# Local attention beside a routing descent: the descent's logarithm as one ScalarE activation, and the first unit's V parts in three PSUM banks

## The chip, the cores and the metric

One Trainium2 chip, one core. The metric is the device time of one execution in microseconds, the median of several runs. The engines are named as in the profile: PE (TensorE), with PEld for its weight loads, DVE (VectorE), ACT (ScalarE), POOL (GpSimd) and SP (SyncE), which issues the DMAs here.

## The reference, cut to what matters

The whole reference is a two-layer model in float32: attention with a relative bias, a mixture of eight experts, then a layer with local attention plus routed attention, and a feed-forward layer with quantised operands. The change touches the second layer's attention alone. That layer computes, from the same normalised `x` of 2 x 1024 tokens by 128:

```python
def _light_attn(...):       # 8 heads of 64, windows of 64 with one neighbour on either side
    q, k, v = split(layernorm(x) @ qkv_w)
    attn = softmax(where(valid, q @ k.T * 64 ** -0.5, -max))
    return (attn @ v) @ out_w

def _coor_descent(s, k):    # 20 rounds, for each of 4 rows of 1024 scores
    logk, b, a, cur = log(k), -s, 0, 4.0
    for _ in range(20):
        a = cur * (logk - logsumexp((s + b) / cur))
        b = -relu(s + a)
        cur = max(cur * 0.7, 0.03)
    return exp((s + a + b) / cur)
```

The scores that the descent returns decide which 128 tokens of each batch go to the routed attention (a top-128 of each row). Each round needs an exponential of 4 x 1024 numbers, their sum for each row, and the logarithm of that sum.

## The kernel before, in words

The program is a sequence of stages, each a block in which every engine runs its own list of instructions; semaphores join them, and the order within an engine is the order in which the code calls it. The change lies in `window_attention` (from line 748), the stage that runs local attention and, woven into it by hand, the descent (class `Route`, whose buffers are named `R.…` in the code and `cd_…` in the trace).

**Local attention.** 8 units, each one pair of heads of one batch. A unit has four projection products of 128 x 512 (`project`, two for q, two for k; L890), four V parts (`project_v`, two 128-token blocks each, three in the last; L898), and four steps of two query tiles. So there are 32 steps `s`. A step goes round the engines: `qk` on PE (L876) writes scores; `mask_max` on DVE (L978) adds the mask and finds the row maximum, four times 128 x 256; `exponent` on ACT (L1070), four times; `invert` on DVE (L987); the scaling on POOL (L858); `turn_probs` on PE (L910), eight transposes; `copy_turned` on ACT (L1079), 128 x 1024; `pv` on PE (L926); `store` on DVE (L994). The main loop on each engine runs ahead by `LOOK` = 3 steps for scores and `AHEAD` = 2 for exponents. One projection and one V part of the next unit are done in each step and copied out of PSUM by ACT (`copy_projection`, L1088 and L1090; `copy_v`, L1096). The projections of later units share one PSUM bank `proj`, the V parts one bank `v_ps`, so each product waits until the one before is copied.

**The descent.** The 4 x 1024 scores lie as 128 x 32 in `R.s`. Round `n` is: ACT's `exponentials(n)` (L1103) writes the exponentials and their sum for each partition; PE's `sum_exponentials(n)` (L934) adds the partitions of a row and spreads the sum, 128 x 1, into `sum_ps`; DVE's `descend(n)` takes the logarithm with `add_scaled_log` (L1206 to L1219), a series of 14 small instructions on 128 x 1 (line L1218 runs three times) in which most wait for the one before through the semaphore `R.chain` (`link`), and then makes the next `w` (L1016 to L1023), 128 x 32. Rounds 0 to 3 (`EARLY` = 4) come before the first step, between the projections and V parts of the first unit; rounds 4 to 19 come one in each step of `DESCENT`, which is steps 0 to 15. From step 17 on DVE has one round of the top-128 in each step instead (`choose8`, L1031 and L1034).

ACT runs `Exp` and `Copy` only in this stage of the kernel before. Where a function is not in the table set that ACT holds, the built program has an `ACT_TABLE_LOAD` ahead of it.

Of the kernel before, what the change touches and what calls it, by code (L numbers as in the profile page):

```python
# [17 lines left out]
I32 = mybir.dt.int32  # L18
# [42 lines left out]
class Beside:  # L61
# [9 lines left out]
    def tensor(self, pe):  # L71
        pass
# [685 lines left out]
def window_attention(nc, S):  # L758
# [35 lines left out]
    with ExitStack() as held:  # L794
# [24 lines left out]
        def weights(which, pair):  # L819
            lo = which * L1_HEADS * DH + pair * P  # L820
            return W[:, lo:lo + P]

        def product(u, n):
            return FIRST_PROJ[n] if u == 0 else proj[:, :]

        @block.sync
        def _(sp):
# [36 lines left out]
        def _(pe):  # L864
# [16 lines left out]
            def project(u, n):  # L881
                which, half = PARTS[n]
                pair, b = u // BATCH, u % BATCH
                if n == 0 and u == 0:
                    pe.wait_ge(R.qkv_in, 48)
                    pe.wait_ge(R.edges_zeroed, 2 * BATCH)
                if u > 0:
                    pe.wait_ge(proj_copied, PROJ * u + n)
                lo = PAD + half * BANK
                pe.matmul(product(u, n), weights(which, pair), S.XLT[:, b, lo:lo + BANK],  # L890
                          start=True, stop=True).then_inc(projected, 1)

            def project_v(u, part):
                pair, b = u // BATCH, u % BATCH
                if NV * u + part > 0:
                    pe.wait_ge(v_copied, NV * u + part)
                for n, kb in enumerate(V_PARTS[part]):
                    last = pe.matmul(v_ps[:, n * P:(n + 1) * P], S.XLT[:, b, kb * P:(kb + 1) * P], weights(2, pair),  # L898
                                     start=True, stop=True)
                last.then_inc(v_ready, 1)  # L900

# [46 lines left out]
            for n in range(LOOK):  # L948
                project(1, n)
            for s in range(LOOK):  # L950
                qk(s)
            for s in range(STEPS):
                u, tp = s // TP, s % TP
                turn_probs(s)
                if PROJ + s + LOOK < PROJ * UNITS:
                    project((PROJ + s + LOOK) // PROJ, (s + LOOK) % PROJ)
                if u + 1 < UNITS:
                    project_v(u + 1, tp)
                if s in DESCENT:
                    sum_exponentials(DESCENT[s])  # L960
                if s + LOOK < STEPS:
                    qk(s + LOOK)
                pv(s)

        @block.vector
        def _(dve):
# [37 lines left out]
            def start_descent():  # L1004
                dve.wait_ge(R.hops, R.S_IN)
                dve.tensor_reduce(R.smax4[:, :], R.s4[:, :], AX.X, ALU.max).then_inc(R.max_reduced, 1)

                link(dve.memset(R.m[:, :], 0.0))
                dve.memset(R.w[:, :], 0.0).then_inc(R.shifted, 1)
                dve.wait_ge(R.max_spread, 1)  # L1010
                link(dve.tensor_copy(R.smax[:, :], sum_ps[:, 0:1]))

            def descend(n):

                temp = R.temps[n]
                dve.tensor_scalar(R.c[:, :], R.m[:, :], -1.0, temp * R.LOGK, ALU.mult, ALU.add)  # L1016
                dve.wait_ge(R.summed, n + 1)
                add_scaled_log(dve, link, R.log, R.a[:, :], sum_ps[:, 0:1], -temp, R.c[:, :])
                if n + 2 < len(R.temps):
                    dve.tensor_scalar(R.relu[:, :], R.s[:, :], R.a[:, :], 0.0, ALU.add, ALU.max)  # L1020

                    link(dve.scalar_tensor_tensor(R.m[:, :], R.a[:, :], -1.0, R.smax[:, :], ALU.mult, ALU.min))
                    dve.scalar_tensor_tensor(R.w[:, :], R.s[:, :], R.m[:, :], R.relu[:, :], ALU.subtract,  # L1023
                                             ALU.subtract).then_inc(R.shifted, 1)
                else:
                    dve.tensor_scalar(R.w[:, :], R.s[:, :], R.a[:, :], 0.0, ALU.add, ALU.min).then_inc(R.shifted, 1)

            def choose8(n):

# [32 lines left out]
        def _(act):  # L1062
# [30 lines left out]
            def copy_v(u, part):  # L1093
                act.wait_ge(v_ready, NV * u + part + 1)
                kbs = V_PARTS[part]
                act.activation(v[:, u % BATCH, kbs[0]:kbs[-1] + 1, :].rearrange("p a b -> p (a b)"),  # L1096
                               v_ps[:, 0:len(kbs) * P], ACT.Copy).then_inc(v_copied, 1)

            def exponentials(n):

# [3 lines left out]
                else:  # L1104
                    act.activation(R.e[:, :], R.w[:, :], ACT.Exp, scale=1.0 / R.temps[n]).then_inc(R.scored, 1)

            for n in range(PROJ):
                if n % 2 == 0:
                    exponentials(n // 2)
                copy_projection(0, n)  # L1110
            for part in range(NV):
                if part % 2 == 0:
                    exponentials(2 + part // 2)
                copy_v(0, part)
            for n in range(LOOK):
                copy_projection(1, n)
            for s in range(AHEAD):
                exponent(s)
            for s in range(STEPS):
                u, tp = s // TP, s % TP  # L1120
                if s in DESCENT:
                    exponentials(DESCENT[s])
                elif s == len(DESCENT):
                    exponentials(len(R.temps) - 1)
                copy_turned(s)
                if s + AHEAD < STEPS:
                    exponent(s + AHEAD)
                if PROJ + s + LOOK < PROJ * UNITS:
                    copy_projection((PROJ + s + LOOK) // PROJ, (s + LOOK) % PROJ)
                if u + 1 < UNITS:  # L1130
                    copy_v(u + 1, tp)
# [23 lines left out]
class Route:  # L1155
# [12 lines left out]
    def __init__(self, nc, held):  # L1168
# [6 lines left out]
        self.hops, self.chain = sem("route_hops"), sem("route_chain")  # L1175
        self.own_ready, self.max_reduced, self.max_spread = sem("own4_ready"), sem("row_max"), sem("row_max_spread")
        self.shifted, self.expd, self.summed, self.scored = sem("cd_shifted"), sem("cd_exp"), sem("cd_summed"), sem("cd_scored")
        self.chosen8 = sem("route_chosen8")

        def tensor(name, *shape):  # L1180
# [5 lines left out]
        self.a, self.m, self.c = tensor("cd_a", P, 1), tensor("cd_m", P, 1), tensor("cd_c", P, 1)  # L1186
        self.relu, self.w, self.e = tensor("cd_relu", P, self.SUB), tensor("cd_w", P, self.SUB), tensor("cd_e", P, self.SUB)
        self.part, self.log = tensor("cd_part", P, 1), tensor("cd_log", P, 8)
# [8 lines left out]
def add_scaled_log(dve, link, work, dst, value, factor, base):  # L1197

    k, m, above, below, v, v2, series = [work[:, n:n + 1] for n in range(7)]
    bits = value.bitcast(I32)
    link(dve.tensor_scalar(m.bitcast(I32), bits, 0x007FFFFF, 0x3F800000, ALU.bitwise_and, ALU.bitwise_or))  # L1206
    dve.tensor_scalar(above, m, math.sqrt(2.0), None, ALU.add)
    link(dve.tensor_scalar(below, m, math.sqrt(2.0), 2.0 * factor, ALU.subtract, ALU.mult))
    link(dve.reciprocal(m, above))
    dve.tensor_scalar(k.bitcast(I32), bits, 23, None, ALU.logical_shift_right)  # L1210
    link(dve.tensor_tensor(v, below, m, ALU.mult))
    dve.tensor_scalar(k, k.bitcast(I32), -126.5, factor * math.log(2.0), ALU.add, ALU.mult)
    link(dve.tensor_tensor(v2, v, v, ALU.mult))
    unit = (2.0 * factor) ** 2
    dve.tensor_tensor(k, k, base, ALU.add)
    link(dve.tensor_scalar(series, v2, 1.0 / (9.0 * unit ** 4), 1.0 / (7.0 * unit ** 3), ALU.mult, ALU.add))
    for n in (5, 3, 1):
        link(dve.tensor_scalar(series, series, v2, 1.0 / (n * unit ** ((n - 1) // 2)), ALU.mult, ALU.add))  # L1218
    link(dve.scalar_tensor_tensor(dst, series, v, k, ALU.mult, ALU.add))  # L1219


class RouteScores(Beside):
# [942 lines left out]
```

## Time and profile before

| what | value |
|---|---|
| median of 3 runs | 1434.6 us (1432.03 to 1435.5) |
| profiled execution, its own time | 1436.0 us |
| its span in the trace | 1434.1 us |
| mean granted PE clock | 0.918 |
| busy in the span: PE, DVE, ACT, POOL | 88%, 66%, 48%, 41% |
| the changed stage in the trace | about 998 to 1207 us |

A time in the trace is counted from the span's start. "Idle before, <-releaser" is how long the engine had nothing to do ahead of an instruction, and whose semaphore ended it. [...]

### The profile page before, as it was taken

Reading aid. Unit: us, or ns where it says so; the run is one execution under the profiler, and the core shown is the slowest. Engines: PE = TensorE matmul, PEld = TensorE weight load, DVE = VectorE, ACT = ScalarE, POOL = GpSimd, SP = SyncE. Lnnn points to the kernel's source line nnn. Section 1 sums busy time; section 2 is a strip of 40 time slices with the busy share of each in tenths; the row PEclk is TensorE's granted clock in tenths of the full one; section 3 lists DMA queues with packets and bytes.
Section 4 is the critical chain, followed back from the end, with each engine's and each line's share of the span. In section 5 each row is a group of like instructions: output and inputs, shape, how many; then the busy total and the mean of one; then the engine's idle time right before and its main releaser. Section 6 shows DMA issues by size and latency. Waiting matters only on the chain. (4 is left out here: it accounts for less than half of the span.)

```text
span 1434.1 us, 22238 instructions
## 1 busy us (share of the span) xinstructions
PE 1264.3 (88%) x7549; PEld 781.0 (54%) x7549; DVE 948.5 (66%) x2407; ACT 693.5 (48%) x1302; POOL 593.0 (41%) x344
## 2 busy tenths in 40 slices
PE   5999999999999999999994999995588886966565
PEld 2455555555555555555553666652366665844444
DVE  4777677677767767767773444446489887264796
ACT  3766666666666666666661222222277773002221
POOL 1766666666666666666670000001023332020143
PEclk9999999999999999999997899996699997575697
DMA  5333535335353353533331000001000001010000
GB/s 170 76 97 100 150 98 151 97 91 149 97 152 98 93 151 96 150 96 94 93 99 40 23 23 23 22 0 32 0 1 2 3 2 27 19 45 0 0 8 22
DMA packets 106382, 96.42 MB, mean 67 GB/s; under 512 B 22556, under 2 KB 103392, under 8 KB 106224
## 3 DMA queue, kind: packets, MB, share of 16 engines
q1 hardware_dynamic: 106274, 95.05, 24.7%
q8 instruction: 59, 0.97, 0.3%
q14 instruction: 49, 0.40, 0.1%
HBM read 26.64 MB, written 1.23 MB: 19 GB/s over the span
## 5 line engine op out<-in xcount | busy, mean ns | idle before, releaser
L529 POOL TENSOR_TENSOR probs<-probs,row_inv 128x1024 f32<-128x1024 f32 x256 | 479.7, 1895 | 235.2 <-DVE row_inv L470 235.2
L465 DVE CUSTOM_DVE_ANT_0 probs<-scores,bias_table 128x1024 f32<-128x1024 f32 x256 | 303.3, 1222 | 192.8 <-PE scores L347 185.8
L538 ACT ACTIVATE probs<-probs,neg_max 128x1024 f32<-128x1024 f32 x256 | 293.5, 1148 | 250.4 <-DVE neg_max L465 250.4
L423 PE MATMUL out_ps<-probsT,v 128*64 128x256 f32 x2048 | 252.2, 389 | 10.2 <-issue 6.1
L347 PE MATMUL scores<-kT,qT 64*128 64x512 f32 x1024 | 254.4, 615 | 4.5 <-DVE neg_max L465 4.5
L423 PEld LDWEIGHTS out_ps<-probsT,v 128*64 128x64 f32 x2048 | 139.0, 138 | 160.1 <-issue 101.8
L478 DVE STREAM_TRANSPOSE flat<-probs 128x1024 f32<-128x1024 f32 x128 | 158.1, 1235 | 3.7 <-DMA probsT<-flat 2.1
L347 PEld LDWEIGHTS scores<-kT,qT 64*128 64x128 f32 x1024 | 88.1, 186 | 120.0 <-issue 104.1
L405 PE MATMUL turned<-ident,probs 128*128 128x128 f32 x1024 | 139.9, 280 | 1.6 <-POOL probs L529 1.6
L405 PEld LDWEIGHTS turned<-ident,probs 128*128 128x128 f32 x1024 | 109.7, 141 | 53.0 <-issue 46.2
L546 ACT ACTIVATE probsT<-turned 128x1024 f32<-128x1024 f32 x128 | 128.3, 1002 | 2.0 <-PE turned L405 2.0
L647 PE MATMUL hidden_ps<-XT,w 128*128 128x512 f32 x256 | 118.2, 605 | 0.7 <-DVE hidden L730 0.7
L858 POOL TENSOR_TENSOR l_probs_n<-l_probs,l_inv 128x1024 f32<-128x1024 f32 x32 | 60.6, 1895 | 137.4 <-DVE l_inv L987 137.4
L684 ACT ACTIVATE silu<-hidden_ps 128x512 f32<-128x512 f32 x64 | 38.2, 597 | 128.9 <-PE hidden_ps L647 128.9
L1259 POOL MEMSET XLT<- 128x64 f32 x4 | 0.4, 152 | 232.7 <-POOLq L150 232.7
L730 DVE TENSOR_TENSOR hidden<-silu,hidden_ps 128x512 f32<-128x512 f32 x64 | 44.0, 688 | 68.8 <-ACT silu L684 68.7
L647 PEld LDWEIGHTS hidden_ps<-XT,w 128*128 128x128 f32 x256 | 47.2, 195 | 48.6 <-issue 47.1
L658 PEld LDWEIGHTS y_ps<-w2s,hidden 128*128 128x128 f32 x512 | 60.7, 192 | 18.6 <-DVE hidden L730 18.1
L2012 POOL TENSOR_TENSOR f_rounded_y<-f_rounded_y,f_magic 128x704 f32<-128x704 f32 (+1 forms) x12 | 18.5, 1540 | 116.1 <-DVE f_rounded_y L1747 116.1
L1070 ACT ACTIVATE l_probs<-l_neg,l_neg_max 128x256 f32<-128x256 f32 x128 | 63.3, 496 | 6.4 <-DVE l_neg_max L978 4.4
L658 PE MATMUL y_ps<-w2s,hidden 128*128 128x128 f32 x512 | 62.6, 275 | 1.4 <-DVE hidden L730 1.4
L372 PE MATMUL proj<-XT,w_qkv 128*128 128x512 f32 x120 | 61.4, 594 | 0.0
(272 smaller groups left out, 1621.5 us busy)
## 6 DMA issues: line engine op xcount, KB each, us to landing
probsT<-flat SPq DMA_DIRECT2D x1024, 64.0 KB, 2.0
bias_table<-bias_vec SPq DMA_DIRECT2D x16, 960.0 KB, 7.3
w<-in_L_ffn_w SPq DMA_DIRECT2D x16, 128.0 KB, 2.1
X<-in_L_attn_x SPq DMA_DIRECT2D x2, 512.0 KB, 5.4
w_qkv<-in_L_attn_Wkv SPq DMA_DIRECT2D x16, 64.0 KB, 2.1
w2s<-in_L_ffn_w SPq DMA_DIRECT2D x8, 128.0 KB, 2.2
slot_rows<-rank_dram SPq DMA_DIRECT2D x2, 512.0 KB
out<-X SPq DMA_DIRECT2D x4, 256.0 KB, 2.3
```

The costliest lines, as they stand in the source:

```text
L347: last = pe.matmul(scores[:, h, half * BANK:(half + 1) * BANK], qT[h * DH:(h + 1) * DH, b, t * P:(t + 1) * P], kT[h * DH:(h + 1) * DH, b, ...
L372: pe.matmul(product(u, n), W[:, parity, which, :], tokens, start=True, stop=True).then_inc(projected, 1)
L405: last = pe.transpose(turned[:, kb * P:(kb + 1) * P], probs[:, m % RING, 0, kb * P:(kb + 1) * P], S.ident[:, :])
L423: last = pe.matmul(out_ps[h * DH:(h + 1) * DH, cols], v[:, b, kb, h * DH:(h + 1) * DH], rhs, start=kb == 0, stop=kb == KB - 1)
L465: dve.tensor_tensor_reduce(probs[:, m % RING, h, :], scores[:, h, :], table[:, parity, h, t * P:t * P + SEQ], -1.0, 3e38, ALU.add, ALU.min ...
L478: dve.transpose(flat[:, G % FLAT_RING, s, :, :].rearrange("p q (k j) -> p q k j", j=BLOCK), probs[:, m % RING, 1, :].rearrange("p (k q j) ...
L529: pool.tensor_tensor(probs[:, m % RING, h, :], probs[:, m % RING, h, :], inv[:, m % RING, h:h + 1].broadcast_to([P, SEQ]), ALU.mult).then_ ...
L538: act.activation(probs[:, m % RING, h, :], probs[:, m % RING, h, :], ACT.Exp, bias=neg_max[:, m % RING, h:h + 1], scale=-1.0, accum_out=su ...
L546: act.activation(probsT0[:, G % GROUP_RING, :, s * P:(s + 1) * P], turned[:, :].rearrange("p (a b) -> p a b", b=P), ACT.Copy).then_inc(tur ...
L647: last = pe.matmul(hidden_ps[:, half, n, :], w13[:, parity, n, half * P:(half + 1) * P], S.XT[:, c * BANK:(c + 1) * BANK], start=True, sto ...
L658: last = pe.matmul(y_ps[:, j % 2, t * P:(t + 1) * P], hidden[:, j % 2, half, t * P:(t + 1) * P], w2s[:, parity, half, :], start=half == 0, ...
L1070: ins = act.activation(probs[:, s % RING, h, t, :], neg[:, s % RING, h, t, :], ACT.Exp, bias=neg_max[:, s % RING, h, t:t + 1], scale=-1.0, ...
```

## The change

It does five things, and leaves the rest of the program alone.

- The logarithm is one ACT activation, `logarithm(n)`, which reads `sum_ps` and writes `R.log` (128 x 1). `add_scaled_log` is gone. `descend` keeps the level as its negative (`neg_a`) and has four DVE instructions where it had 18: `neg_a` from the logarithm, `m`, `w`, and the next `c`.
- ACT's list is `exponentials`, `logarithm`, `exponentials`, … with the copies between. In a step: logarithm of round 4 + `s`, `copy_turned`, exponentials of round 5 + `s`, the four exponents, the two copies.
- The sum on PE moves from behind the V part of its step to the step's start.
- Ahead of the first step the sums stand one product earlier, and the first unit's V parts go to the banks `v_ps`, `proj`, `out_ps`, `v_ps` and no longer all to `v_ps`; the second unit's projections wait for the second V part's copy.
- `qk(0)` comes right behind the fourth sum and the second unit's projections stand between the first scores, and ACT's copies of them between the first exponents.

```diff
+        FIRST_V = [v_ps, proj, out_ps, v_ps]
...
-            pe.wait_ge(R.chain, 2)
-            for n in range(PROJ):
+            pe.wait_ge(R.chain, 1)
+            project(0, 0)
+            sum_exponentials(0)
+            for n in range(1, 3):
                 project(0, n)
-                if n % 2 == 1:
-                    sum_exponentials(n // 2)
-            for part in range(NV):
+            sum_exponentials(1)
+            project(0, 3)
+            for part in range(2):
                 project_v(0, part)
-                if part % 2 == 1:
-                    sum_exponentials(2 + part // 2)
-            for n in range(LOOK):
-                project(1, n)
+            sum_exponentials(2)
+            for part in range(2, NV):
+                project_v(0, part)
+            project(1, 0)
+            sum_exponentials(3)
             for s in range(LOOK):
                 qk(s)
+                if s + 1 < LOOK:
+                    project(1, s + 1)
             for s in range(STEPS):
                 u, tp = s // TP, s % TP
+                if s in DESCENT:
+                    sum_exponentials(DESCENT[s])
                 turn_probs(s)
...
-                if s in DESCENT:
-                    sum_exponentials(DESCENT[s])
...
             def descend(n):
-                temp = R.temps[n]
-                dve.tensor_scalar(R.c[:, :], R.m[:, :], -1.0, temp * R.LOGK, ALU.mult, ALU.add)
-                dve.wait_ge(R.summed, n + 1)
-                add_scaled_log(dve, link, R.log, R.a[:, :], sum_ps[:, 0:1], -temp, R.c[:, :])
+                dve.wait_ge(R.logged, n + 1)
+                if n > 0:
+                    dve.wait_ge(R.chain, links[0])
+                link(dve.scalar_tensor_tensor(R.neg_a[:, :], R.log[:, :], R.temps[n], R.c[:, :], ALU.mult, ALU.add))
                 if n + 2 < len(R.temps):
-                    dve.tensor_scalar(R.relu[:, :], R.s[:, :], R.a[:, :], 0.0, ALU.add, ALU.max)
-                    link(dve.scalar_tensor_tensor(R.m[:, :], R.a[:, :], -1.0, R.smax[:, :], ALU.mult, ALU.min))
-                    dve.scalar_tensor_tensor(R.w[:, :], R.s[:, :], R.m[:, :], R.relu[:, :], ALU.subtract,
-                                             ALU.subtract).then_inc(R.shifted, 1)
+                    link(dve.tensor_scalar(R.m[:, :], R.neg_a[:, :], R.smax[:, :], None, ALU.min))
+                    dve.tensor_scalar(R.w[:, :], R.s[:, :], R.neg_a[:, :], R.m[:, :], ALU.min,
+                                      ALU.subtract).then_inc(R.shifted, 1)
+                    dve.tensor_scalar(R.c[:, :], R.m[:, :], -R.temps[n + 1] * R.LOGK, None, ALU.add).then_inc(R.chain, 1)
+                    links[0] += 1
...
+            def logarithm(n):
+                act.wait_ge(R.summed, n + 1)
+                act.activation(R.log[:, :], sum_ps[:, 0:1], ACT.Ln).then_inc(R.logged, 1)
...
             for s in range(STEPS):
                 u, tp = s // TP, s % TP
                 if s in DESCENT:
-                    exponentials(DESCENT[s])
-                elif s == len(DESCENT):
-                    exponentials(len(R.temps) - 1)
+                    logarithm(DESCENT[s])
                 copy_turned(s)
+                if s in DESCENT:
+                    exponentials(DESCENT[s] + 1)
                 if s + AHEAD < STEPS:
                     exponent(s + AHEAD)
```

**The order on ACT in two steps of the descent.** Before (line numbers of the kernel before; `l_probsT<-l_turned_ps` is `copy_turned`, `l_probs,l_sums` the exponents, `cd_e` the exponentials of the descent):

```order
L1103 ACTIVATE cd_e,cd_part<-cd_w 128x32
L1079 ACTIVATE l_probsT<-l_turned_ps 128x1024
L1070 ACTIVATE l_probs,l_sums<-l_neg,l_neg_max 128x256 x4
L1090 ACTIVATE l_kT<-l_proj 128x512
L1096 ACTIVATE l_v<-l_v_ps 128x256
```

And of the change, one step (its own line numbers; `cd_log<-cd_sum_ps` is the logarithm):

```order
L1123 ACT_TABLE_LOAD
L1123 ACTIVATE cd_log<-cd_sum_ps 128x1
L1093 ACTIVATE l_probsT<-l_turned_ps 128x1024
L1117 ACT_TABLE_LOAD
L1117 ACTIVATE cd_e,cd_part<-cd_w 128x32
L1084 ACTIVATE l_probs,l_sums<-l_neg,l_neg_max 128x256 x4
L1104 ACTIVATE l_kT<-l_proj 128x512
L1110 ACTIVATE l_v<-l_v_ps 128x256
```

The step has one activation more, and a table load ahead of the logarithm and another ahead of the exponentials. The whole program has 51 such loads, and had 11.

**The order on PE ahead of the first step.** Before (`l_scores`, `l_turned_ps` and `l_proj` from `XLT,light_qkv` are projections, `l_v_ps` the V parts, `cd_sum_ps` the sums):

```order
L938 MATMUL cd_sum_ps<-smax,own 128x1
L890 MATMUL l_scores<-XLT,light_qkv 128x512 x2
L934 MATMUL cd_sum_ps<-cd_part,same_row 128x1
L890 MATMUL l_turned_ps<-XLT,light_qkv 128x512 x2
L934 MATMUL cd_sum_ps<-cd_part,same_row 128x1
L898 MATMUL l_v_ps<-light_qkv,XLT 128x128 x4
L934 MATMUL cd_sum_ps<-cd_part,same_row 128x1
L898 MATMUL l_v_ps<-light_qkv,XLT 128x128 x5
L934 MATMUL cd_sum_ps<-cd_part,same_row 128x1
L890 MATMUL l_proj<-XLT,light_qkv 128x512 x3
L876 MATMUL l_scores<-l_kT,l_qT 128x256 x12
```

And of the change:

```order
L897 MATMUL l_scores<-XLT,light_qkv 128x512
L943 MATMUL cd_sum_ps<-cd_part,same_row 128x1
L897 MATMUL l_scores<-XLT,light_qkv 128x512
L897 MATMUL l_turned_ps<-XLT,light_qkv 128x512
L943 MATMUL cd_sum_ps<-cd_part,same_row 128x1
L897 MATMUL l_turned_ps<-XLT,light_qkv 128x512
L907 MATMUL l_v_ps<-light_qkv,XLT 128x128 x2
L907 MATMUL l_proj<-light_qkv,XLT 128x128 x2
L943 MATMUL cd_sum_ps<-cd_part,same_row 128x1
L907 MATMUL l_out_ps<-light_qkv,XLT 128x128 x2
L907 MATMUL l_v_ps<-light_qkv,XLT 128x128 x3
L897 MATMUL l_proj<-XLT,light_qkv 128x512
```

The first sum stands behind one projection where it stood behind two, and the V parts are in three banks; the fourth sum and the first scores follow these rows.

## Rows read from the trace of the kernel before

**Rows 1.** Busy times of stretches: us, PE, PEld, DVE, ACT, POOL, granted clock, DMA, GB/s.

```profile
998.36:1040.39 42.03, 24.60 (x75) 13.84 (x76) 16.89 (x103) 12.30 (x38) 6.68 (x11) 0.65 0.00 1
1040.39:1129.60 89.21, 79.06 (x652) 58.67 (x651) 80.84 (x436) 65.14 (x208) 28.42 (x15) 0.99 0.01 1
1129.60:1207.00 77.40, 61.57 (x551) 46.41 (x549) 66.20 (x192) 51.79 (x150) 28.43 (x15) 0.97 0.01 2
```

**Rows 2.** Timeline of ACT through one descent step: start, duration, instruction, [idle before].

```profile
1060.86 0.47 ACT L1096 ACTIVATE l_v<-l_v_ps 128x384 f32<-128x384 f32 x1
...
1062.61 0.23 ACT L1103 ACTIVATE cd_e<-cd_w 128x32 f32<-128x32 f32 x1 [1.29 <-DVE cd_w L1023]
...
1062.84 1.00 ACT L1079 ACTIVATE l_probsT<-l_turned_ps 128x1024 f32<-128x1024 f32 x1
...
1063.99 0.51 ACT L1070 ACTIVATE l_probs<-l_neg,l_neg_max 128x256 f32<-128x256 f32 x1
...
1065.98 0.57 ACT L1090 ACTIVATE l_kT<-l_proj 128x512 f32<-128x512 f32 x1
...
1066.45 0.36 ACT L1096 ACTIVATE l_v<-l_v_ps 128x256 f32<-128x256 f32 x1
...
1068.21 0.23 ACT L1103 ACTIVATE cd_e<-cd_w 128x32 f32<-128x32 f32 x1 [1.40 <-DVE cd_w L1023]
```

**Rows 3.** Waits on ACT from 1062 to 1124: us in total, times, longest.

```profile
ACT cd_e L1103 <- DVE cd_w L1023: 15.1, 11, 1.4
```

**Rows 4.** Timeline of DVE in the same step: first and last of the descent, the next mask.

```profile
1064.27 0.15 DVE L1016 TENSOR_SCALAR cd_c<-cd_m 128x1 f32<-128x1 f32 x1
...
1067.33 0.22 DVE L1219 SCALAR_TENSOR_TENSOR cd_a<-cd_log 128x1 f32<-128x1 f32 x1
...
1067.93 0.25 DVE L1023 SCALAR_TENSOR_TENSOR cd_w<-s,cd_m,cd_relu 128x32 f32<-128x32 f32 x1
...
1068.10 0.42 DVE L978 CUSTOM_DVE_ANT_0 l_neg<-l_scores,l_masks 128x256 f32<-128x256 f32 x1
```

**Rows 5.** Table loads and their neighbours on ACT, in two other stages.

```profile
31.12 0.60 ACT L561 ACTIVATE v<-turned 128x512 f32<-128x512 f32 x1 [0.30 <-PE turned L381]
31.73 1.28 ACT L538 ACT_TABLE_LOAD   x1
...
971.22 1.28 ACT L202 ACT_TABLE_LOAD   x1 [4.27 <-PEq L595]
...
972.65 0.20 ACT L202 ACTIVATE ln_std<-ln_var 128x4 f32<-128x4 f32 x1
```

**Rows 6.** Timeline ahead of the first step, and `copy_turned` of steps 0 and 15.

```profile
1002.32 0.60 ACT L1088 ACTIVATE l_qT<-l_scores 128x512 f32<-128x512 f32 x1 [2.18 <-PE l_scores L890]
...
1018.60 2.05 PE L890 MATMUL l_proj<-XLT,light_qkv 128*128 128x512 f32 x2
...
1026.11 1.97 PE L876 MATMUL l_scores<-l_kT,l_qT 64*128 64x256 f32 x8
...
1028.23 0.42 DVE L978 CUSTOM_DVE_ANT_0 l_neg<-l_scores,l_masks 128x256 f32<-128x256 f32 x1 [6.45 <-PE l_scores L876]
...
1038.39 1.97 PE L910 MATMUL l_turned_ps<-ident,l_probs_n 128*128 128x128 f32 x8 [3.75 <-POOL l_probs_n L858]
...
1040.39 1.02 ACT L1079 ACTIVATE l_probsT<-l_turned_ps 128x1024 f32<-128x1024 f32 x1 [5.56 <-PE l_turned_ps L910]
...
1124.44 1.00 ACT L1079 ACTIVATE l_probsT<-l_turned_ps 128x1024 f32<-128x1024 f32 x1
```

**Rows 7.** Busy times of single steps: one of the descent, two of the choices.

```profile
1062.84:1068.44 5.60, 4.87 (x41) 3.57 (x40) 5.22 (x31) 4.06 (x15) 1.90 (x1) 1.00 0.01 3
...
1188.19:1193.01 4.82, 3.21 (x32) 2.32 (x32) 4.51 (x15) 2.98 (x9) 1.90 (x1) 1.00 0.00 0
1193.01:1198.58 5.57, 3.69 (x24) 2.99 (x24) 5.12 (x9) 2.98 (x10) 2.84 (x2) 0.69 0.00 0
```

**Rows 8.** PE's transposes of one step at full clock, from the timeline.

```profile
1066.10 1.09 PE L910 MATMUL l_turned_ps<-ident,l_probs_n 128*128 128x128 f32 x8
```

More of the change, by code:

```diff
@@ L821, in weights, with v_product @@
             return W[:, lo:lo + P]
+        FIRST_V = [v_ps, proj, out_ps, v_ps]
         def product(u, n):
             return FIRST_PROJ[n] if u == 0 else proj[:, :]
+        def v_product(u, part):
+            return FIRST_V[part] if u == 0 else v_ps
         @block.sync
@@ L888, in project @@
                     pe.wait_ge(proj_copied, PROJ * u + n)
+                if u == 1 and n == 0:
+                    pe.wait_ge(v_copied, 2)
                 lo = PAD + half * BANK
@@ L894, in project_v @@
                 pair, b = u // BATCH, u % BATCH
-                if NV * u + part > 0:
+                if u > 0:
                     pe.wait_ge(v_copied, NV * u + part)
+                elif part == NV - 1:
+                    pe.wait_ge(v_copied, 1)
                 for n, kb in enumerate(V_PARTS[part]):
-                    last = pe.matmul(v_ps[:, n * P:(n + 1) * P], S.XLT[:, b, kb * P:(kb + 1) * P], weights(2, pair),
+                    last = pe.matmul(v_product(u, part)[:, n * P:(n + 1) * P], S.XLT[:, b, kb * P:(kb + 1) * P], weights(2, pair),
                                      start=True, stop=True)
@@ L1006, in start_descent @@
                 dve.tensor_reduce(R.smax4[:, :], R.s4[:, :], AX.X, ALU.max).then_inc(R.max_reduced, 1)
-                link(dve.memset(R.m[:, :], 0.0))
+                dve.memset(R.c[:, :], -R.temps[0] * R.LOGK)
                 dve.memset(R.w[:, :], 0.0).then_inc(R.shifted, 1)
@@ L1096, in copy_v @@
                 act.activation(v[:, u % BATCH, kbs[0]:kbs[-1] + 1, :].rearrange("p a b -> p (a b)"),
-                               v_ps[:, 0:len(kbs) * P], ACT.Copy).then_inc(v_copied, 1)
+                               v_product(u, part)[:, 0:len(kbs) * P], ACT.Copy).then_inc(v_copied, 1)
             def exponentials(n):
@@ L1105, in exponentials @@
                     act.activation(R.e[:, :], R.w[:, :], ACT.Exp, scale=1.0 / R.temps[n]).then_inc(R.scored, 1)
+            def logarithm(n):
+                act.wait_ge(R.summed, n + 1)
+                act.activation(R.log[:, :], sum_ps[:, 0:1], ACT.Ln).then_inc(R.logged, 1)
+            exponentials(0)
             for n in range(PROJ):
+                copy_projection(0, n)
                 if n % 2 == 0:
[L1109 to L1113, printed above, removed]
-                copy_v(0, part)
-            for n in range(LOOK):
+                    logarithm(n // 2)
+                else:
+                    exponentials(n // 2 + 1)
+            for part in range(2):
+                copy_v(0, part)
+            logarithm(2)
+            copy_v(0, 2)
+            exponentials(3)
+            copy_v(0, 3)
+            copy_projection(1, 0)
+            logarithm(3)
+            for n in range(1, LOOK):
                 copy_projection(1, n)
-            for s in range(AHEAD):
-                exponent(s)
+                exponent(n - 1)
+            exponentials(EARLY)
             for s in range(STEPS):
@@ L1177, in __init__ @@
         self.shifted, self.expd, self.summed, self.scored = sem("cd_shifted"), sem("cd_exp"), sem("cd_summed"), sem("cd_scored")
+        self.logged = sem("cd_logged")
         self.chosen8 = sem("route_chosen8")
@@ L1185, in __init__ @@
         self.smax4, self.smax = tensor("smax4", self.ROWS, 1), tensor("smax", P, 1)
-        self.a, self.m, self.c = tensor("cd_a", P, 1), tensor("cd_m", P, 1), tensor("cd_c", P, 1)
-        self.relu, self.w, self.e = tensor("cd_relu", P, self.SUB), tensor("cd_w", P, self.SUB), tensor("cd_e", P, self.SUB)
-        self.part, self.log = tensor("cd_part", P, 1), tensor("cd_log", P, 8)
+        self.neg_a, self.m, self.c = tensor("cd_neg_a", P, 1), tensor("cd_m", P, 1), tensor("cd_c", P, 1)
+        self.w, self.e = tensor("cd_w", P, self.SUB), tensor("cd_e", P, self.SUB)
+        self.part, self.log = tensor("cd_part", P, 1), tensor("cd_log", P, 1)
         self.score4, self.left = tensor("score4", self.ROWS, SEQ), tensor("left4", self.ROWS, 2, SEQ)
@@ L1194, in __init__ @@
         self.edges_zeroed = sem("light_edges_zeroed")
[L1197 to L1219, printed above, removed]
 class RouteScores(Beside):
```

2 lines of the change are left out of this document (1 added, 1 removed).

## The prediction

> **What bounds the kernel now.** I read the busy times by stretch first. The changed stage falls into three: 42.0 us ahead of the first `copy_turned`, where no engine is busy for much more than half the time; 89.2 us with one descent round in each step, where DVE is busy for 80.8; and 77.4 us with the choices [rows 1]. Then one step of the middle stretch on ACT: the step repeats after 5.60 us (1062.61 to 1068.21) and ends with ACT idle for 1.40, released by DVE's `w` [rows 2]. The waits say that this is the rule: from 1062 to 1124 ACT waited 11 times for that `w` and for nothing else, 15.1 us in all [rows 3]. On DVE in the same step, the descent runs from 1064.27 to the next mask at 1068.10, so 3.83 of the 5.60 us [rows 4], and DVE is busy for 5.22 of them [rows 7]. So DVE decides the middle stretch, with the descent as the larger part of its step, and ACT has 1.40 us to spare in each step. The stretch ahead is a chain: sum, logarithm on DVE, exponentials, sum.
>
> **What the change takes off DVE.** Of the 18 small instructions of a round four stay. Their like is the tail of the old round, four instructions from 1067.33 to 1068.10, so I take 0.8 us [rows 4]. DVE's step falls from 5.60 to 5.60 - 3.83 + 0.8 = 2.6 us. DVE no longer decides; the question is who does.
>
> **What it puts on ACT.** ACT's own work in a step before, from start to start [rows 2]: exponentials 0.23, `copy_turned` 1.00, four exponents 1.99 (1063.99 to 1065.98), projection copy 0.47, V copy 0.36. That is 4.05, and 4.08 on average with the larger V part, 0.47, in one step of four. The rest of 5.60 is the 1.40 of idling and 0.15 ahead of the exponents. The change adds the logarithm: 128 x 1, whose nearest row is a 128 x 4 activation of 0.20 us [rows 5]. And it adds two table loads, since the built order has one ahead of the logarithm and one ahead of the next exponentials. A load takes 1.28 us in both rows [rows 5]. What stands around a load: the first began 0.01 us after the instruction before it ended, and the next activation behind the second began 0.15 us after the load ended (971.22 + 1.28 = 972.50, then 972.65), itself partly a wait for DVE. So the gap is between 0 and 0.16 us for each load, and I take 0.10. ACT's step becomes 4.08 + 0.20 + 2 x 1.28 + 2 x 0.10 = 7.05 us, with bounds of 6.85 and 7.15.
>
> Does anything in the round add to that? Behind the logarithm DVE needs 0.8 us for `w`, while ACT does `copy_turned` (1.00) and the load (1.28): covered. The exponentials end some 2.6 us into ACT's step and the next logarithm comes some 4.2 us later, with the exponents, copies and a load between; in that time PE needs only the sum, which now stands at the head of its step, and then the eight transposes that the next `copy_turned` waits for, 1.09 us [rows 8]. Covered too, by over 2 us. Behind the waiting sum on PE are transposes, projection, V part and scores, which are one to two steps ahead of their users. PE has 4.87 us of work in a step [rows 7], POOL 1.90. So ACT is the bound at 7.05 us, where DVE was at 5.60.
>
> From `copy_turned` of step 0 to that of step 15 is 84.05 us before [rows 6], 15 steps of 5.60. After it is 15 x 7.05 = 105.75, so **+21.7 us**. From step 15 to 16 ACT needs one load, which takes the place of the idle time: +0.1.
>
> **Ahead of the first step.** Here the DVE series was on the chain four times, and the change replaces it by the logarithm and loads, and lets ACT do copies in the gaps. ACT's first copy starts at 1002.32 as before, since it waits for the first projection [rows 6]. From there ACT's queue is nearly without waits up to the fourth logarithm: five projection copies of 0.60, V copies of 3 x 0.36 and 0.47, three exponentials of 0.23, four logarithms of 0.20, and seven loads of 1.28 with 0.10 each: 3.0 + 1.55 + 0.7 + 0.8 + 9.66 = 15.7 us, so it ends at 1018.0. The 0.8 us of DVE follow, then the first mask at 1018.8; its scores, now right behind the fourth sum, are there by then. Before it was 1028.23: 9.4 us earlier. From the first mask to `copy_turned` of step 0 it was 12.16 us (1040.39 - 1028.23). Between the second and third scores now stands a projection on PE, up to 2.05 us [rows 6] beside a mask (four of 0.42 that overlap, some 1.4), so 0.65 late. Net **-8.7 us**. The bounds: PE's work here ran at a granted clock of 0.65 on average [rows 1]; if the change let it run at 2.4 GHz, the scores and transposes of 1.97 each [rows 6] would take some 1.1, as [rows 8], and some 3 us more would go, -12; if ACT meets a wait of some 0.4 us for a slow projection at each of its copies, -6.
>
> The other edits cost nothing: the V parts' banks and the moved sum only take away waits on PE, which ACT's queue covers; the second unit's wait for two V copies is met when it comes. If ACT's loads were not there, the next cover would be PE's 4.87 us. The choices (77.4 us) have no logarithm and so no loads; they begin with ACT ahead by the same distance as now, and I take them as unchanged.
>
> **The sum.** +21.7 + 0.1 - 8.7 = +13.1 us on the profiled execution's 1436.0, which is 1449.1. That execution was 1.4 above the median of 1434.6, so I predict **1447.7** for the median. The low end is 15 x (6.85 - 5.60) - 12 = +6.8, so 1441; the high end 15 x (7.15 - 5.60) - 6 = +17.3, and 0.3 us more in each step, 4.5 in all, where PE's clock drops now and then: 1457. About 0.3%, or 4.3 us, is what a measurement can tell from no change.
>
> **The rivals.**
> *Faster: no switching in the steps.* If the chip kept one table for both functions, the 40 added loads would be gone. ACT's step would be 4.28, PE would decide with some 4.9 [rows 7], and the steps would give 15 x (5.60 - 4.9) = 10.5 us, the stretch ahead 8.7 + 7 x 1.38 = 18.4: 1434.6 - 28.9 = 1406. For a load of price x in place of 1.28 the sum is 15 x (2x - 1.12) - 8.7 - 7 x (1.28 - x), zero at x = 0.93 us; below that the change is faster. Against it: both loads in the rows take 1.28, and the built order has 51 loads for 11. [...] Chance 0.05.
>
> *Slower still: a switch costs more than its load.* Were each switch to take a second 1.28 us of ACT, a step would be 9.4 and the stretch ahead 7 x 1.28 longer: 15 x 3.8 + 0.3 = +57, so 1492. Against it are the 0.01 us before one load and the 0.15 behind the other [rows 5]. [...] Chance 0.04.
>
> [...] So a drop now and then, inside the range; lasting: 0.05.
>
> *The loss and the gain nearly cancel.* Steps at the low bound of 6.85 and a stretch ahead that gains 15 or more: up to +4, 1438. Chance 0.06.
>
> **How the numbers follow.** The forecast has 0.80, and its own bounds make the range, 1441 to 1457; the four rivals are left out with 0.20. Faster is the first rival, 0.05; within 0.3% the last, 0.06; slower the rest, 0.89.
>
> **What would show it.** Right: 51 table loads in the profile, of 1.28 us; ACT's busy time some 55 us up (40 loads and 20 logarithms) and hardly an idle on ACT in the steps; `copy_turned` every 7.0 us for steps 0 to 15; the first mask near 1019; DVE's waits in the steps put down to ACT's logarithm. Wrong: steps of 5 us or less (no loads, or cheap ones), of over 9 (a drain, or PE at 0.50), or a first mask later than 1023.

## The result, and the profile after

| | before | after |
|---|---|---|
| median | 1434.37 us (1430.41 to 1437.23, 8 runs) | 1439.13 us (1438.56 to 1441.68, 8 runs) |
| profiled execution, its span | 1436.0, 1434.1 us | 1438.6, 1436.7 us |

The ratio is 1.0045, with a 95% interval of 1.0029 to 1.0061: slower by 4.8 us, where 13 were forecast. The time is 1.9 us below the low end of the range.

The page of the kernel after, busy time of each engine with its share of the span and its instructions:

```profile
PE 1260.1 (88%) x7549; PEld 775.3 (54%) x7549; DVE 902.8 (63%) x2127; ACT 746.3 (52%) x1362; POOL 592.1 (41%) x344
```

Of the 51 table loads 41 lie in the changed stage, 40 more than in the kernel before. Here they are as the group view gives them (count, us in all, mean ns): ahead of the logarithms, of the descent's exponentials, of the first exponents, and of the last round's exponentials:

```profile
L1123 ACT ACT_TABLE_LOAD x20 | 25.7, 1283 | 0.4
L1117 ACT ACT_TABLE_LOAD x19 | 24.4, 1283 | 0.6 <-PEq L150 0.3
...
L1084 ACT ACT_TABLE_LOAD x1 | 1.3, 1283 | 0.0
L1119 ACT ACT_TABLE_LOAD x1 | 1.3, 1283 | 0.0
```

The three stretches that answer to [rows 1], with the same columns (the granted clock is the share of PE's full speed; the records of every trace here have two values of it, 1.00 and 0.50, and a number between is their mean over the stretch):

```profile
998.36:1031.00 32.64, 22.34 (x86) 13.48 (x88) 11.05 (x50) 26.48 (x57) 5.98 (x11) 0.79 0.00 1
1031.00:1134.00 103.00, 78.68 (x640) 55.73 (x636) 41.61 (x216) 102.13 (x246) 28.41 (x15) 1.00 0.01 1
1134.00:1207.00 73.00, 59.96 (x536) 44.89 (x536) 60.44 (x178) 52.32 (x153) 28.42 (x15) 1.00 0.01 2
```

In the middle stretch ACT is busy for 102.13 of 103.00 us, where DVE had 80.84 of 89.21: the bound has gone from DVE to ACT, as forecast. One step of ACT there, which answers to [rows 2] (the accumulator reads and three of the four exponents are left out):

```profile
1061.93 0.17 ACT L1123 ACTIVATE cd_log<-cd_sum_ps 128x1 f32<-128x1 f32 x1
1061.99 1.02 ACT L1093 ACTIVATE l_probsT<-l_turned_ps 128x1024 f32<-128x1024 f32 x1
1063.03 1.28 ACT L1117 ACT_TABLE_LOAD   x1
1064.32 0.23 ACT L1117 ACTIVATE cd_e<-cd_w 128x32 f32<-128x32 f32 x1
...
1064.55 0.49 ACT L1084 ACTIVATE l_probs<-l_neg,l_neg_max 128x256 f32<-128x256 f32 x1
...
1066.52 0.57 ACT L1102 ACTIVATE l_qT<-l_proj 128x512 f32<-128x512 f32 x1
1067.00 0.36 ACT L1110 ACTIVATE l_v<-l_v_ps 128x256 f32<-128x256 f32 x1
1067.38 1.28 ACT L1123 ACT_TABLE_LOAD   x1
1068.67 0.17 ACT L1123 ACTIVATE cd_log<-cd_sum_ps 128x1 f32<-128x1 f32 x1
```

No row has an idle time. From logarithm to logarithm it is 6.74 us: 4.10 of ACT's old work, 1.29 for each load with its gaps, and 0.06 for the logarithm, since `copy_turned` starts 0.06 us after it although the logarithm itself shows 0.17. The waits of DVE from 1035 to 1130 (us in total, times, longest) name ACT, as forecast:

```profile
DVE l_inv L1001 <- ACT l_probs L1084: 26.6, 14, 2.1
DVE cd_neg_a L1032 <- ACT cd_log L1123: 26.0, 15, 1.9
```

Ahead of the first step (for [rows 6]), the first copy, the fourth logarithm, the first mask, the second score, the first transposes and the first `copy_turned`, then `copy_turned` of step 15, from the timelines:

```profile
1001.47 0.60 ACT L1102 ACTIVATE l_qT<-l_scores 128x512 f32<-128x512 f32 x1 [2.16 <-PE l_scores L897]
...
1016.02 0.17 ACT L1123 ACTIVATE cd_log<-cd_sum_ps 128x1 f32<-128x1 f32 x1
...
1016.94 0.41 DVE L992 CUSTOM_DVE_ANT_0 l_neg<-l_scores,l_masks 128x256 f32<-128x256 f32 x1
...
1018.45 1.13 PE L881 MATMUL l_scores<-l_kT,l_qT 64*128 64x256 f32 x8 [2.06 <-DVE l_neg_max L992]
...
1026.14 1.97 PE L919 MATMUL l_turned_ps<-ident,l_probs_n 128*128 128x128 f32 x8 [2.18 <-POOL l_probs_n L863]
...
1028.15 1.02 ACT L1093 ACTIVATE l_probsT<-l_turned_ps 128x1024 f32<-128x1024 f32 x1 [3.13 <-PE l_turned_ps L919]
...
1129.68 1.02 ACT L1093 ACTIVATE l_probsT<-l_turned_ps 128x1024 f32<-128x1024 f32 x1
```

The spans of the two profiled executions differ by 2.6 us, which the two timelines divide so:

| piece | before | after | difference | forecast |
|---|---|---|---|---|
| up to the first projection copy | 1002.32 | 1001.47 | -0.85 | 0 |
| from it to `copy_turned` of step 0 | 38.07 | 26.68 | -11.39 | -8.7 |
| step 0 to 15 | 84.05 | 101.53 | +17.48 | +21.7 |
| step 15 to 16 | 5.16 | 5.28 | +0.12 | +0.1 |
| step 16 to 31 | 72.21 | 71.34 | -0.87 | 0 |
| from there to the end | 232.3 | 230.4 | -1.9 | 0 |

The first piece and the last two, -3.6 together, are less than the runs of one kernel differ among themselves (before: 1430.41 to 1437.23). I give them no cause.

### The profile page after: what moved, and what is told of

It reads as the page before. It is cut to its first block and busy times, and to the rows that moved or that the text cites. A ratio compares the mean times of both kernels' runs of the same rounds, so it can differ in the third digit from the quotient of the medians.

```text
span 1436.7 us, 22039 instructions
## 1 busy us (share of the span) xinstructions
PE 1260.1 (88%) x7549; PEld 775.3 (54%) x7549; DVE 902.8 (63%) x2127; ACT 746.3 (52%) x1362; POOL 592.1 (41%) x344
```

## The experiments

Each was compared with runs of the kernel before on its own chip: e1 to e4 on one, where that kernel's median was 1434.88 us, e5 to e8 on another, where it was 1434.01. A difference taken between the two groups, or to the kernel after, can be off by some 0.9 us for that. Each diff has the lines that matter, with "..." where others stand between; it is against the kernel after, but for e3 (against the kernel before), e4 (against e3) and e7 (against e2). Beside the time I read from each trace how long it is from the first projection copy to `copy_turned` of step 0 ("ahead") and the mean distance of `copy_turned` in steps 0 to 15 ("step"):

| kernel | median us | ratio to before, 95% | ahead | step |
|---|---|---|---|---|
| before | | | 38.07 | 5.60 |
| after | 1439.13 | 1.0045 [1.0029, 1.0061] | 26.68 | 6.77 |
| e1 no loads | 1409.93 | 0.9835 [0.9796, 0.9874] | 19.75 | 5.15 |
| e2 one set | 1409.73 | 0.9836 [0.9806, 0.9867] | 19.75 | 5.15 |
| e3 early order | 1424.86 | 0.9928 [0.9899, 0.9957] | 26.06 | 5.65 |
| e4 early logarithm | 1423.51 | 0.9928 [0.9908, 0.9947] | 27.48 | 5.60 |
| e5 a load more | 1462.62 | 1.0181 [1.0161, 1.0202] | 26.53 | 8.28 |
| e6 order only | 1438.01 | 1.0029 [1.0016, 1.0043] | 26.05 | 6.61 |
| e7 one set, level ahead | 1404.36 | 0.9787 [0.9770, 0.9803] | 20.37 | 4.85 |
| e8 one bank | 1444.63 | 1.0070 [1.0053, 1.0087] | 29.16 | 6.77 |

### e1: the activation without its table

```diff
-                act.activation(R.log[:, :], sum_ps[:, 0:1], ACT.Ln).then_inc(R.logged, 1)
+                act.activation(R.log[:, :], sum_ps[:, 0:1], ACT.Copy).then_inc(R.logged, 1)
```

> The changed kernel with Copy in place of the logarithm, the same tile in and out: Copy is in the table set that ACT holds, so the 40 added table loads go and nothing else (the descent's numbers are then not the reference's). Theory, the loads are the loss: ACT's step falls from 6.75 us by two loads of 1.295 to some 4.2, PE's 5.0 us decide, the steps give about 15 x 1.75 = 26 us and the stretch ahead up to 9: 1404 to 1410 us. Rival, the way sum - ACT - DVE - ACT is the loss, whoever computes the logarithm: the step stays near 6.7 and the time within 3 us of 1439.

1409.93 us: the whole difference to the kernel after, 29.2 us, is the loads. It is less than 40 x 1.29 = 52 us, because the steps meet their next bound at 5.15 us: 15 x (6.77 - 5.15) = 24.3 us are won in the steps and 6.9 ahead of them (the spans of the two traces differ by 29.9).

### e2: both functions in one set

```diff
+            nc.add_instruction(mybir.InstLoadActFuncSet(name=nc.get_next_instruction_name(), act_func_set_id=6,
+                                                        engine=mybir.EngineType.Activation, ins=[], outs=[]))
             exponentials(0)
```

> The changed kernel with one table load, put by hand at the head of the stage, of the set that holds both functions; the loads ahead of each logarithm and exponential are then gone, 11 in the program as before. Theory: the same time as with Copy within 2 us, 1404 to 1410, and faster than both kernels. Rival, a logarithm of that set costs more or ACT switches inside the set: 1420 or more.

1409.73 us, the same as without loads, and with the whole computation. The edit names the set by a number, 6. That it holds both functions, this run shows: the group view of this kernel has one load in the stage in place of 41, and behind it the stage's 20 logarithms (159 ns on average, 171 in the kernel after) and 21 exponentials of the descent (228 ns in both) run without another:

```profile
L1125 ACT ACT_TABLE_LOAD x1 | 1.3, 1283 | 0.3 <-PEq L150 0.3
```

So there is a set with both functions, and this run does without the other 40 loads, which came with the program as it was built; which sets those load, no trace shows. The step did not fall to the 4.9 us of PE's work. This kernel's timeline, first ACT's first copy and `copy_turned` of steps 0 and 15, then one step over three engines, has a reason:

```profile
1001.03 0.60 ACT L1102 ACTIVATE l_qT<-l_scores 128x512 f32<-128x512 f32 x1 [2.36 <-PE l_scores L897]
...
1020.78 1.02 ACT L1093 ACTIVATE l_probsT<-l_turned_ps 128x1024 f32<-128x1024 f32 x1 [3.60 <-PE l_turned_ps L919]
...
1097.99 1.01 ACT L1093 ACTIVATE l_probsT<-l_turned_ps 128x1024 f32<-128x1024 f32 x1
```

```profile
1051.61 1.89 POOL L863 TENSOR_TENSOR l_probs_n<-l_probs,l_inv 128x1024 f32<-128x1024 f32 x1 [3.21 <-DVE l_inv L1001]
...
1051.97 0.15 ACT L1123 ACTIVATE cd_log<-cd_sum_ps 128x1 f32<-128x1 f32 x1
...
1052.16 1.36 DVE L1032 SCALAR_TENSOR_TENSOR cd_neg_a<-cd_log,cd_c 128x1 f32<-128x1 f32 x1 [0.31 <-ACT cd_log L1123]
...
1054.14 0.23 ACT L1117 ACTIVATE cd_e<-cd_w 128x32 f32<-128x32 f32 x1 [1.10 <-DVE cd_w L1035]
```

The level, one column, takes 1.36 us. It ends at 1053.52, and POOL's scaling, which began before it, at 1053.50. ACT's exponential waits 1.10 us behind it.

### e3 and e4: only the new order ahead of the first step, then with early logarithms on ACT

e3 is the kernel before with the change's lists of PE and ACT up to the first step, and its banks; the logarithm stays on DVE, and the steps stay as they were:

```diff
-            for n in range(PROJ):
+            project(0, 0)
+            sum_exponentials(0)
+            for n in range(1, 3):
                 project(0, n)
...
+            project(1, 0)
+            sum_exponentials(3)
             for s in range(LOOK):
                 qk(s)
+                if s + 1 < LOOK:
+                    project(1, s + 1)
```

> The new order ahead of the first step alone (sums one product earlier, V parts in three banks, the scores right behind the fourth sum); the logarithm is the old DVE series, the steps are those of before, no load is added. Theory A, the order made the gain ahead of the first step: first mask near 1018.5, steps of 5.60 us, about 9 us under the kernel before, 1424 to 1428. Theory B, the ACT logarithm made it: at most 3 us under the kernel before, 1431 to 1435.

1424.86 us: 10 us faster than before. Ahead it takes 26.06 us, slightly less than the kernel after. The first copy, the first mask and the first `copy_turned` of this kernel:

```profile
1001.33 0.60 ACT L1102 ACTIVATE l_qT<-l_scores 128x512 f32<-128x512 f32 x1 [1.84 <-PE l_scores L897]
...
1016.18 0.42 DVE L992 CUSTOM_DVE_ANT_0 l_neg<-l_scores,l_masks 128x256 f32<-128x256 f32 x1
...
1027.39 1.02 ACT L1093 ACTIVATE l_probsT<-l_turned_ps 128x1024 f32<-128x1024 f32 x1 [4.62 <-PE l_turned_ps L919]
```

The first mask comes 14.85 us behind the first copy, where it came 25.91 behind it before [rows 6]. Of these 11.1 us, 6.45 are DVE's wait for the first scores, which stood behind the second unit's projections on PE; here the mask does not wait.

e4 adds to e3 the logarithm on ACT in rounds 0 to 3 with the short descent, and eight loads:

```diff
             for n in range(PROJ):
                 copy_projection(0, n)
-                if n % 2 == 1:
+                if n % 2 == 0:
+                    logarithm(n // 2)
+                else:
                     exponentials(n // 2 + 1)
```

> The new order ahead of the first step with the ACT logarithm in rounds 0 to 3, the old DVE series and the old order in the steps: 8 loads more than before, all ahead of the first step. Both theories: the gain of 11.5 us ahead of the first step stays and the steps are at 5.60, so 1422 to 1425. Theory A has it within 3 us of the run with the order alone, theory B 8 us or more below that.

1423.51 us, with the same ratio as e3; ahead it takes 27.48. The logarithm on ACT wins nothing here: the loads cost what the series on DVE did. The gain ahead belongs to the order.

### e5: a load more in each step

```diff
                 if s in DESCENT:
                     logarithm(DESCENT[s])
+                    act.activation(R.spare[:, :], R.same_row[:, 0:1], ACT.Sqrt)
```

> The kernel after, with one dummy activation of a third function (a square root of a 128x1 column) behind each step's logarithm, so that the sixteen steps have 16 table loads more, 67 in all. Theory (a switch of tables costs its load of 1.28 us, some 0.01 us on either side of it, and nothing more): each step is 1.30 us for the load and about 0.1 us for the short activation longer, 6.75 -> 8.1 to 8.2 us; 15 x 1.37 = 21 us and one step more, 1461 us (1459 to 1463). Rival (ACT drains at a switch, or what stands behind it has to refill): over 2 us in each step, 1471 us or more. Rival (a load can lie beside a wait of ACT's): under 1.2 us in each step, below 1457 us.

1462.62 us, inside what the first theory gave; the step grows by 1.51 us. From this kernel's timeline of ACT:

```profile
1067.44 0.17 ACT L1123 ACTIVATE cd_log<-cd_sum_ps 128x1 f32<-128x1 f32 x1
1067.62 1.28 ACT L1148 ACT_TABLE_LOAD   x1
1068.92 0.20 ACT L1148 ACTIVATE cd_spare<-same_row 128x1 f32<-128x1 f32 x1
1069.03 1.00 ACT L1093 ACTIVATE l_probsT<-l_turned_ps 128x1024 f32<-128x1024 f32 x1
```

The load waits for the logarithm's end (0.18 after its start, where a copy came after 0.06), takes 1.28, and the next function starts 0.02 later. No drain or refill of a microsecond stands on either side of it.

### e6: the whole new order, the logarithm still on DVE

```diff
-                dve.wait_ge(R.logged, n + 1)
...
-                link(dve.scalar_tensor_tensor(R.neg_a[:, :], R.log[:, :], R.temps[n], R.c[:, :], ALU.mult, ALU.add))
+                dve.wait_ge(R.summed, n + 1)
+                add_scaled_log(dve, link, R.log, R.a[:, :], sum_ps[:, 0:1], -temp, R.c[:, :])
```

> The kernel after in its whole new order, steps included, but with the old logarithm on DVE (its series on every round) and so without the 40 extra loads. Theory (the new order of the steps needs a short descent, since in it ACT's exponential of the round stands between the descent and the four exponentials of the step, whose end the inversion waits for): descent 3.83 + exponential 0.3 + exponentials 2.0 + inversion and store 0.6 us follow one another, 6.7 us a step in place of 5.6, which gives 15 x 1.1 = 16 us more than the early order alone (1424.9), 1441 us (1437 to 1445). Rival (DVE does its masks in the gap and stays the bound of the step at 5.6 us): 1425 us (1422 to 1428).

1438.01 us, within 0.1% of the kernel after. The step is 6.61 us, near the 6.7 of the theory, and ACT waits in it, as this kernel's waits from 1045 to 1110 and two rows of its ACT timeline say:

```profile
ACT cd_e L1117 <- DVE cd_w L1037: 24.3, 9, 2.7
```

```profile
1063.35 0.23 ACT L1117 ACTIVATE cd_e<-cd_w 128x32 f32<-128x32 f32 x1 [2.72 <-DVE cd_w L1037]
...
1070.01 0.23 ACT L1117 ACTIVATE cd_e<-cd_w 128x32 f32<-128x32 f32 x1 [2.72 <-DVE cd_w L1037]
```

In this order the series makes ACT idle for 2.72 us in each step; in the kernel after, two loads take 2.58 of its step. That the two take the same time is a coincidence of these two lengths. With the series the new order of the steps costs 13 us (against e3). No run has the short descent without loads in the old order of the steps, so what the new order is worth by itself there is not shown.

### e7: one set, and the level ahead of the scaling

```diff
                 if s + AHEAD < STEPS:
                     exponent(s + AHEAD)
+                if s + 1 in DESCENT:
+                    logarithm(DESCENT[s + 1])
...
+                if s + 1 in DESCENT:
+                    descend(DESCENT[s + 1])
                 if s + AHEAD < STEPS:
                     invert(s + AHEAD)
```

It starts from e2; the calls at the head of the step remain for step 0 alone.

> The kernel with both functions in one set (one load at the head of the stage), and the round's logarithm moved ahead of the step's two copies and the descent ahead of the inversion, so that DVE's short instructions do not run beside POOL's scaling. Theory (the step of 5.10 us is set by the level instruction, 1.36 us in place of 0.16 as long as POOL scales, and by ACT's wait of 1.1 us behind it): the wait goes, PE's 4.87 us of work bounds the step at 4.9 to 5.0, so 15 x 0.1 to 0.2 = 1.5 to 3 us, 1406.5 to 1408.5 us. Rival (the step is bound by PE's work and its waits for copies already, the stretched instruction costs nothing): 1409 to 1411 us, the same. Rival (the inversion, now behind the descent, delays POOL): slower than 1411 us.

1404.36 us: 5.4 us below e2, 2.1 below the low end of what the theory gave, and the fastest of all. From its timeline:

```profile
1055.30 0.16 DVE L1032 SCALAR_TENSOR_TENSOR cd_neg_a<-cd_log,cd_c 128x1 f32<-128x1 f32 x1
...
1056.26 1.89 POOL L863 TENSOR_TENSOR l_probs_n<-l_probs,l_inv 128x1024 f32<-128x1024 f32 x1 [2.83 <-DVE l_inv L1001]
...
1056.94 0.22 ACT L1119 ACTIVATE cd_e<-cd_w 128x32 f32<-128x32 f32 x1
```

The level is done before POOL begins and takes 0.16 us; ACT's exponential no longer waits. Of the 5.4 us, 15 x (5.15 - 4.85) = 4.5 lie in the steps. The theory was short of that because it started from a step of 5.10 us where e2 has 5.15, and took PE's 4.87 us, read from one step of the kernel before, as the least that a step can be: behind the first step, of 5.96, most here are 4.72. Now PE is what bounds the steps, as its busy time in this stretch says, 50.00 of 50.00 us at a granted clock of 1.00 (columns as in [rows 1]):

```profile
1040.00:1090.00 50.00, 50.00 (x428) 37.57 (x425) 27.44 (x154) 42.80 (x146) 19.17 (x11) 1.00 0.01 2
```

(The edit moves the logarithm on ACT as well as the descent on DVE; what each does for the 4.5 us is not told apart.)

### e8: the first unit's V parts in one bank again

```diff
         def v_product(u, part):
-            return FIRST_V[part] if u == 0 else v_ps
+            return v_ps
...
-                if u > 0:
+                if NV * u + part > 0:
                     pe.wait_ge(v_copied, NV * u + part)
-                elif part == NV - 1:
-                    pe.wait_ge(v_copied, 1)
```

> The kernel after, but the first unit's four V parts go through one bank again, each waiting for the copy of the one before, and everything else as changed. Theory (ahead of the first step ACT's queue with its seven loads is what is waited for, so V parts in several banks are worth next to nothing): 1439 to 1441 us. Rival (the banks let PE run on, keep its clock up and make part of the 11.5 us won ahead of the first step): 1442 to 1446 us, with the first turn 3 us or more later.

1444.63 us. Nearer to the rival, in time and in cause: ahead it takes 29.16 us, from 1000.15 to 1029.31, 2.5 more than the kernel after (the rival said 3 or more), and the steps are equal. (The two ratios' intervals overlap, so how much of the 5.5 us between the medians the banks account for is open; the traces show 2.5.) This kernel's waits of PE from 1000 to 1020, then two rows of PE's timeline:

```profile
PE l_v_ps L905 <- ACT l_v L1108: 3.5, 3, 2.6
```

```profile
1013.31 1.92 PE L897 MATMUL l_proj<-XLT,light_qkv 128*128 128x512 f32 x2
...
1015.38 1.76 PE L881 MATMUL l_scores<-l_kT,l_qT 64*128 64x256 f32 x8
```

PE waits 3.5 us for V copies, and behind these waits it works at a lower clock: the granted clock from 1012 to 1020 is 0.71 here and 0.90 in the kernel after, and in the first half of it, 1012 to 1016, 0.50 and 0.80, with PE busy throughout in both.

## Why the prediction was wrong, point by point

**DVE decides before, ACT after: right.** The stretches and the waits above show it. The DVE tail of a round was taken at 0.8 us; from `neg_a` at 1062.13 to the end of `c` at 1062.93 it is 0.80.

**ACT's step of 7.05 us: the mechanism right, two terms too large. This is the step that failed.** It was put together as 4.08 + 0.20 + 2 x 1.28 + 2 x 0.10. Measured are 4.10 + 0.06 + 2 x 1.29 = 6.74. The 0.20 for the logarithm was a duration, while all other terms were counted from start to start; here the next activation begins before the logarithm's own end, 0.06 us into its 0.17. The 0.10 of gap at each load was taken between 0 and 0.16 and is 0.01. The low bound of 6.85 carried the 0.20 too, so it did not bound: the mean step is 6.77. Over 15 steps the two terms make (7.05 - 6.77) x 15 = 4.2 us, +17.5 and not +21.7. With these 4.2 the forecast would have been 1443.5, and with the 2.7 of the next point 1440.8. The other 1.7 us to the measured 1439.13 are less than the runs of one kernel differ; they have no cause here.

**The stretch ahead at -8.7: measured -11.4, near the bound of -12.** The queue of ACT from the first copy to the end of the fourth logarithm was put at 15.7 us and is 14.7, mostly for the same two reasons. From the first mask (1016.94) to `copy_turned` it was 12.81 and is 11.21: PE, with no idle time in the timeline from 1012 to 1016, came to the second and third score with a granted clock of 1.00, 1.13 us each where [rows 6] have 1.97, at 0.56. I had named that as a bound and taken the lower clock as the value. The eight transposes behind PE's 2.18 us of idling still took 1.97, at 0.50. No run shows the 2.4 GHz that the prediction's bound speaks of; what the traces have is the share, and with it 1.13 us at 1.00.

**"The other edits cost nothing … which ACT's queue covers": wrong.** The V parts' banks are worth 2.5 us ahead of the first step (e8): PE waits 3.5 us without them and does what follows at a lower clock (0.50 against 0.80 from 1012 to 1016). How the 2.5 divide between the two is not shown.

**Where the gain ahead came from: only half right.** I put it down to the DVE series leaving the chain. e3 and e6 keep the series and win the same 12 us (26.06 and 26.05 against 38.07). What wins is the new list ahead of the first step: more than half of what it wins up to the first mask is the wait for scores that is gone (6.45 of 11.1 us, e3), and the rest, among the earlier sums and the banks, was not tested apart with the old logarithm. The logarithm on ACT, with its loads, adds nothing to that (26.68, and e4 against e3). Without loads it does, with the short descent: in e1 and e2 the stretch takes 19.75 us, 6.3 less than in e3.

**"The loads make the step slower": right, but so does the order.** e1 shows that without loads the step is 5.15. e6 shows that the new order with the old logarithm is as slow as the kernel after, with ACT idle instead of loading. I never asked what the order would cost by itself.

**Rival "faster: no switching".** It had 0.05, and it is not what this program does: 51 loads are in the trace. But its mechanism is real: e2, with one load in the stage, takes 1409.7 us where the rival's sum gave 1406. Both functions can run behind a single load, as in e2, and in the kernel after they do not: it has 40 loads more. The break-even price, 0.93 us for each load, can't be compared with a run.

**Rival "a switch costs more than its load": ruled out.** The gaps in the rows above are 0.01 to 0.02 us on either side of a load, and e5 grows by 1.51 us a step with an activation and a load. Each load takes 1283 ns in the group views, and the rows have no room for a second 1.28 us beside it.

**A drop of PE's clock that lasts, at 0.05: did not come.** The granted clock of the middle stretch is 1.00, with PE busy for 78.68 of 103.00 us. **"Loss and gain nearly cancel", 1438 at 0.06:** nearest in its number; its condition (steps at the low bound, a gain ahead of 15 us or more) came true in the steps, not ahead.

## What to carry to other kernels

Add up an engine's step from start to start, each term of it: a short instruction's duration is not what it costs when its successor need not wait for it (0.06 us for a logarithm of 0.17 here). Before an activation function is added beside another, count the table loads in the built order (40 more here, 1283 ns each); where one set holds both, load that set by hand, which is worth 29 us here (e2) and turns a slower kernel into the faster one. And test a new order apart from the new instruction it came with: here the order ahead of the loop was worth 10 us alone, and the order within the loop cost 13 us with the old logarithm (e6 against e3). With the new logarithm it was run only beside other changes: 15.6 us slower than e4 with the loads of the steps, 15 faster than e3 without any.

## What the runs showed of the hardware that was not expected

- DVE's level instruction on one column (0.16 us by itself) is held up by POOL's scaling of 128 x 1024. In e2, 20 of the level instruction take 0.158 to 1.895 us with a median of 1.364: all 16 that lie beside a scaling take 1.25 or more, the other four 0.16, and the one shown ends 0.02 us after the scaling. In e7, which moves it ahead of the scaling, the median is 0.160. In the kernel after, ahead of step 0, `cd_w` (0.30 us in the steps) takes 1.59 beside a scaling. In the steps of the kernel after the loads hid this: the level comes at 1068.88, when the scaling (1066.90 to 1068.80) has just ended.
- The kernel before has it too, inside the 3.83 us of its descent [rows 4]. One instruction of the series, which takes 0.15 us in the five rounds without a scaling beside it, takes 0.99 in the 15 with one and ends with it:

```profile
1064.12 1.90 POOL L858 TENSOR_TENSOR l_probs_n<-l_probs,l_inv 128x1024 f32<-128x1024 f32 x1 [3.70 <-DVE l_inv L987]
...
1065.04 0.99 DVE L1211 TENSOR_TENSOR cd_log<-cd_log 128x1 f32<-128x1 f32 x1
```

  So 0.84 of the 5.60 us of DVE's step were a wait that the trace counts as busy. What the old logarithm would take with this instruction away from the scaling was not run.
- Not all of DVE's instructions are held up: beside a scaling the five instructions of the series ahead of that one (L1206 to L1210) take 0.14 to 0.16 us as elsewhere, the masks of 128 x 256 0.42, and the store of 128 x 256, which lies across the scaling's start in e7, 0.39 to 0.40. What decides it stays open.
- The logarithm, 0.17 us, overlaps the next activation (0.06 us from its start to `copy_turned`), but a table load waits for its end (0.18 in e5).
- The load of the set that holds both functions costs the same 1283 ns as the others (e2), and no further load follows for either of the two.
